# DLRM tower: reordered end of the first tile, and two features ahead of quad 5 in the second

## What was changed

ACT splits the last quad of tile 0 before the last chunk of W (chunk 26). In tile 0's gram, the sums of all eight parts stand in front of the moves on ACT and DVE, and the first half's moves stand behind the first two splits of tile 1. On PE, features of tile 0 run eight behind the transposes instead of six, so features 19 and 20 go between gram parts, and 22 and 23 move by one and two parts. In tile 1, features 12 and 13 stand in front of the transposes of quad 5, and features 18 and 19 behind the transposes of h1. One wait of ACT on its own semaphore is added (`w_hi_ready`, F).

```diff
 half_a(t, part), ACT:
                 if part == 0 and t == 0:
                     act.wait_ge(w_lo_ready, F - 2)
+                    act.wait_ge(w_hi_ready, F)
 ACT's list, tile 0:
-            for q in range(NQ):
+            for q in range(NQ - 1):
                 for c in quad_features(q):
                     split_w(c)
                 split_e(0, q)
+            split_w(F - 3)
+            split_w(F - 2)
+            split_e(0, NQ - 1)
+            split_w(F - 1)
 ACT's list, then (DVE's list gets the same with moves 2 and 3 for 0 and 1):
                 sums(u, 0, 2)
                 split_ctx(u)
+                if t == 1:
+                    sums(u, 2, GP)
+                    split_e(t, 0)
+                    move_x(u, 0, 0)
+                    split_e(t, 1)
+                    move_x(u, 0, 1)
+                else:
                 sums(u, 2, 5)
                 move_x(u, 0, 0)
                 sums(u, 5, 6)
                 move_x(u, 0, 1)
                 sums(u, 6, GP)
                 split_e(t, 0)
                 (relu_h2(u - 1) for u >= 1)
                 split_e(t, 1)
                 (both go on:) move_x(u, 1, 0) ...
 PE's list:
             for f in range(F):
                 transpose(0, f)
-                if f >= 6:
-                    embeddings_h1(0, f - 6, f - 5)
+                if f >= 8:
+                    embeddings_h1(0, f - 8, f - 7)
                 if u == 0:
                     gram(u, 0)
                     gram(u, 1)
+                    embeddings_h1(u, 19, 20)
+                    gram(u, 2)
+                    embeddings_h1(u, 20, 21)
+                    gram(u, 3)
                     embeddings_h1(u, 21, 22)
-                    gram(u, 2)
-                    gram(u, 3)
-                    embeddings_h1(u, 22, 23)
                     gram(u, 4)
                     transposes(t, 0)
                     gram(u, 5)
+                    embeddings_h1(u, 22, 23)
+                    gram(u, 6)
                     embeddings_h1(u, 23, 24)
-                    gram(u, 6)
                     gram(u, 7)
 ...
                 if t == 1:
-                    embeddings_h1(t, 13, 16)
+                    embeddings_h1(t, 12, 14)
+                    transposes(t, 5)
+                    embeddings_h1(t, 14, 16)
                     pairs_h1(u)
                     transposes(t, 6)
-                    embeddings_h1(t, 16, 20)
+                    embeddings_h1(t, 16, 18)
                     transpose_h1(u)
+                    embeddings_h1(t, 18, 20)
```

More of the change, by code:

```diff
@@ L349, in _ @@
                 split_ctx(u)
[L350 to L356, removed]
+                if t == 1:
[5 more added lines that the diff above has]
+                else:
+                    sums(u, 2, 5)
+                    move_x(u, 0, 0)
+                    sums(u, 5, 6)
+                    move_x(u, 0, 1)
+                    sums(u, 6, GP)
+                    split_e(t, 0)
                     relu_h2(u - 1)
-                split_e(t, 1)
+                    split_e(t, 1)
                 move_x(u, 1, 0)
@@ L490, in _ @@
                     nc.vector.memset(x_full, 0.0).then_inc(x_zeroed, 1)
[L491 to L497, removed]
+                if t == 1:
+                    sums(u, 2, GP)
+                    split_e(t, 0)
+                    move_x(u, 0, 2)
+                    split_e(t, 1)
+                    move_x(u, 0, 3)
+                else:
+                    sums(u, 2, 5)
+                    move_x(u, 0, 2)
+                    sums(u, 5, 6)
+                    move_x(u, 0, 3)
+                    sums(u, 6, GP)
+                    split_e(t, 0)
                     relu_h2(u - 1)
-                split_e(t, 1)
-                if u >= 1:
+                    split_e(t, 1)
                     copy_y(u - 1)
@@ L738, in _ @@
                 embeddings_h1(t, 8, 12)
[L739 to L744, removed]
                 if t == 1:
-                    embeddings_h1(t, 13, 16)
+                    embeddings_h1(t, 12, 14)
+                    transposes(t, 5)
+                    embeddings_h1(t, 14, 16)
                     pairs_h1(u)
                     transposes(t, 6)
-                    embeddings_h1(t, 16, 20)
+                    embeddings_h1(t, 16, 18)
                     transpose_h1(u)
-                elif t < NT - 1:
+                    embeddings_h1(t, 18, 20)
+                else:
+                    pairs_h1(u, 0, 3)
+                    transposes(t, 5)
+                    pairs_h1(u, 3)
+                    embeddings_h1(t, 12, 13)
+                if 1 < t < NT - 1:
                     embeddings_h1(t, 13, 16)
```

## The computation

```
e = stack([tbl_f[ids[:, f]] for f in range(27)])          # 512 x 27 x 128
z = concat([e.reshape(512, 3456), upper triangle of e @ e^T (351)])
h = concat([z, dense_ctx])                                # 512 x 3823
h = relu(h @ W_top1 + b_top1)                             # 512
h = relu(h @ W_top2 + b_top2)                             # 256
y = h @ W_top3                                            # 1
```

## Where the time went without the edit

| | |
|---|---|
| median of 3 runs | 177.21 us (177.14 to 177.88) |
| the profiled execution | 177.42 us, span 175.6 us, granted TensorE clock 1.000 |
| PE | busy 150.5 us, 86% of the span, 765 matmuls |
| PE's weight loads | 133.7 us, 76% |
| DVE | 112.3 us, 64% |
| ACT | 102.6 us, 58% |
| POOL | 106.6 us, 61% |
| the 16 DMA engines | over 90% busy up to about 31 us, 10 to 20% after it |
| POOL's indirect DMAs | 108, mean 0.951 us on POOL, median 2.6 us from issue to landing |

### Its profile

One profiled execution on the slowest core, in us unless ns is written; L12 is line 12 of the kernel. 1 busy time (PEld: TensorE's weight loads), 2 busy tenths in 40 slices (PEclk: granted clock), 3 DMA queues, 4 the chain that ended last, 5 costly groups with the idle time before them and its releaser, 6 DMA issues.

```text
span 175.6 us, 2254 instructions
## 1 busy us (share of the span) xinstructions
PE 150.5 (86%) x765; PEld 133.7 (76%) x765; DVE 112.3 (64%) x205; ACT 102.6 (58%) x196; POOL 106.6 (61%) x122
## 2 busy tenths in 40 slices
PE   0135995995778997998999999999999999999894
PEld 0013794794667996897989898999898989899892
DVE  3447999998978889124675773045866753669421
ACT  2528979595489796034699363326984624484201
POOL 4777777777777777777577777775777710033000
DMA  5999999812121212121112121212112200000000
GB/s 113 305 376 370 365 374 408 233 47 64 45 62 45 60 49 61 45 60 45 45 45 63 46 60 45 57 48 49 45 49 59 54 24 0 0 0 0 4 0 0
DMA packets 9443, 16.75 MB, mean 95 GB/s; under 512 B 3604, under 2 KB 4120, under 8 KB 9304
## 3 DMA queue, kind: packets, MB, share of 16 engines
q1 hardware_dynamic: 5976, 9.53, 16.3%
q0 software_dynamic: 3456, 7.08, 14.5%
HBM read 16.61 MB, written 0.00 MB: 95 GB/s over the span
## 4 chain that ended last, share of the span: by engine, by line
PE 56%; ACT 12%; DVE 10%; DMA 9%; issue 6%; POOL 6%; ACTq 0%; DVEq 0%
PE h_ps L573 10%; PE h_ps L574 9%; PE h_ps L575 9%; DMA rows<-in_tbl,ids_sb 8%; POOL rows L244 6%; PE gram_ps L602 5%; ACT stage_a L304 5%; PE tp_ps L552 5%; PE gram_ps L676 3%; DVE y L419 3%; PE h_ps L617 3%; PE h_ps L619 3%; PE h_ps L618 3%; ACT y L294 2%; DVE stage_a L427 2%
## 5 line engine op out<-in xcount | busy, mean ns | idle before, releaser
L244 POOL DMA_INDIRECT rows<-in_tbl,ids_sb x108 | 102.7, 951 | 36.8 <-issue 27.7
L573 PE MATMUL h_ps<-w_hi,e 128*128 128x512 f32 x108 | 53.4, 494 | 0.6 <-DVE e L407 0.6
L407 DVE TENSOR_TENSOR e<-tp_ps,e 128x512 fp32r<-128x512 f32 (+1 forms) x28 | 32.0, 1158 | 21.9 <-ACT e L276 21.4
L574 PE MATMUL h_ps<-w_lo,e 128*128 128x512 f32 x108 | 44.1, 408 | 0.0
L575 PE MATMUL h_ps<-w_hi,e 128*128 128x512 f32 x108 | 43.7, 404 | 0.0
L276 ACT ACTIVATE e<-tp_ps 128x512 fp32r<-128x512 f32 (+1 forms) x28 | 28.9, 1055 | 16.1 <-PE tp_ps L552 12.9
L552 PE MATMUL tp_ps<-ident,rows 128*128 128x128 f32 x108 | 22.3, 294 | 17.0 <-DMA rows<-in_tbl,ids_sb 16.1
L573 PEld LDWEIGHTS h_ps<-w_hi,e 128*128 128x128 f32 x108 | 32.9, 304 | 2.5 <-DVE e L407 0.9
L574 PEld LDWEIGHTS h_ps<-w_lo,e 128*128 128x128 f32 x108 | 33.9, 314 | 0.0
L575 PEld LDWEIGHTS h_ps<-w_hi,e 128*128 128x128 f32 x108 | 33.0, 305 | 0.4
L552 PEld LDWEIGHTS tp_ps<-ident,rows 128*128 128x128 f32 x108 | 14.0, 145 | 23.2 <-DMA rows<-in_tbl,ids_sb 10.3
(11 more groups left out here) (67 smaller groups left out, 133.4 us busy)
## 6 DMA issues: line engine op xcount, KB each, us to landing
stage_a<-in_W_top SPq DMA_DIRECT2D x10, 512.0 KB, 5.9
w_pairs<-in_W_pairs SPq DMA_DIRECT2D x1, 1792.0 KB, 9.3
rows<-in_tbl,ids_sb POOLq DMA_INDIRECT x108, 2.6
y<-in_W_top SPq DMA_DIRECT2D x3, 512.0 KB, 10.7
w<-in_W_top SPq DMA_DIRECT2D x1, 512.0 KB
y<-in_W_top SPq DMA_DIRECT2D x1, 256.0 KB, 4.1
out_y<-stage_a SPq DMA_DIRECT2D x4, 0.5 KB
ids_sb<-in_ids SPq DMA_DIRECT2D x1, 40.5 KB, 3.8
```

Of the source, the lines that this page charges most:

```text
L244: nc.gpsimd.indirect_dma_start(rows[:, n % RING, :], None, tables[f], bass.IndirectOffsetOnAxis(ids_sb[:, t, f:f + 1], 0)).then_inc(rows_l ...
L407: nc.vector.tensor_tensor(features(1, fs[0], fs[-1] + 1), tp_ps[k % 2][:, 0:len(fs), :], features(0, fs[0], fs[-1] + 1), ALU.subtract).the ...
L573: nc.tensor.matmul(out, hi, w_hi[:, f, :], start=f == 0, stop=False)
L574: nc.tensor.matmul(out, hi, w_lo[:, f, :], start=False, stop=False)
```

## A guess before measuring

POOL's saturated row issues were taken to bound tile 1 up to 68.07 us, PE after that. Terms of 1.41 + 0.61 + 0.08 = 2.10 us took the median from 177.21 to 175.1, range 174.5 to 176.6.

## Timing with the edit

The kernel now needs 0.78% less time.

The changed kernel takes 176.26 us (median of 20 runs, 175.09 to 177.3), the kernel before 177.63 (median of 15 of the 20 runs beside it, 177.14 to 178.04); the ratio is 0.9922, 95% interval 0.9899 to 0.9945. The other five runs of the kernel before took 181.6 to 182.4 us, and such slow runs are left out of all ratios, medians and ranges here. The change is 1.4 us less; 2.1 were forecast. The times fall into two heaps. Of the 13 runs with a granted clock of 1.00 over the whole span four lie at 175.09 to 175.31, the forecast's 175.1, and nine at 176.14 to 176.77, with none between. The profiled execution has 176.73 us and a span of 174.9, so it belongs to the upper heap.

What follows compares the result with a forecast made beforehand.

Steps and rivals of the forecast that it cites:

- POOL's dates: Tile 1: rows of features 19 and 23 cannot be transposed before 63.06 and 68.07 us, whatever PE's order.
- POOL's own step: POOL's stretch from 4.1 to 66 us: every issue follows the last after 1.25 us.
- The margin in tile 2: Quads 2 to 5 of tile 2 ask for rows 1.5 us or more after landing, so nothing is lost.
- The end of tile 0: Earlier last quad and sums bring quad 2 of tile 1 forward 2.2 us, shrinking to 0.15 at feature 19's row.
- The two features in front of quad 5: Tile 1: features 12 and 13 fill the stop before feature 23's transpose; 1.41 us leave the path behind 68.07.
- Features 18 and 19 behind the h1 transposes: Tile 1, before gram(1, 0): features cover the copies of h1, gaining 0.61 plus 0.08 us.
- The sum: 1.41 + 0.61 + 0.08 = 2.10 us, gram(1, 0) at 78.4 and the median at 175.1.
- the forecast's own range: Whole kernel: 174.7 to 175.6 us for the forecast itself, given a chance of 0.72.
- Rival 3: Rows or a PSUM buffer stop PE behind 68.07, or tile 2's rows slip: 176.6 to 177.2; chance 0.12.
- the whole range: Whole kernel: 174.5 to 176.6 us, reaching to rival 1 and the near end of rival 3.
- rival 1: Tile 1: features 12 and 13 wait 1.1 us for quad 3's low part, gain 1.0, time 176.2; chance 0.10.
- Rival 2: The clock falls in PE's new gap before feature 19's row at 63.06; 1.1 us slower, 178.2; chance 0.06.

Runs made afterwards that it cites:

- first_only: Changed kernel with PE's order in tile 1 as before, so only the end of tile 0 is changed; 177.33 us, ratio 0.9992.
- wp_psum_read: Changed kernel with VectorE's seven pair-weight subtractions reading their first operand from PSUM (meaningless low parts); 175.24 us, ratio 0.9865.
- wp_through_psum: Changed kernel with ScalarE also copying each pair-weight chunk to PSUM and VectorE subtracting from there; 175.98 us, ratio 0.991.
- wp_paced: Changed kernel with ScalarE making unread PSUM copies of each pair-weight chunk, VectorE subtracting from SBUF as before; 175.65 us, ratio 0.9878.
- second_only: Kernel before with only PE's order in tile 1 changed; ratio 0.9874, from three runs at 175.33, 175.44 and 175.8 us.
- before_psum_read: Kernel before with the seven pair-weight subtractions reading their first operand from PSUM (meaningless low parts); 177.49 us.
- fill_mixed: Changed kernel with PE's stop before feature 19's row filled by reordering, and pair-weight chunks 1, 3, 5 through PSUM; 174.68 us, ratio 0.9846.

## Looking back

### Why the prediction was right, and by how much it was not

- **POOL's dates.** Feature 19's and 23's rows as floors: right (62.98; in first_only 63.11 and 68.15). That POOL's own step is a constant that nothing in the change touches: this is the step that failed. The forecast looked at what PE asks of POOL, and counted the later subtractions of the weights only as a wait of PE's ("0.7 later"; they came 1.4 later). They also stand beside POOL, and there one of its DMAs took 4.18 us instead of 0.94.
- **The margin in tile 2** was forecast as 1.5 us or more between a row's landing and PE's asking for it. It was there (about 2 us in wp_psum_read: issued at 94.31, landed 2.5 later, used at 99.0), and too small for this: POOL came 3.1 late, and 1.1 to 1.3 of it reached the end.
- **The end of tile 0** was put at 0.15 us, which the sum leaves out, and measures 0 (first_only 0.9992), with an interval from 0.6 us less to 0.3 more.
- **The two features in front of quad 5** were put at 1.41; 1.32 by the profiles, 1.42 by the medians.
- **Features 18 and 19 behind the h1 transposes** were put at 0.69; 0.70 by the profiles.
- **The sum.** Without the hold-up the kernel takes 175.24 (wp_psum_read), in the forecast's own range. With it, the quad 6 row or a row of tile 2 takes 0.9 to 1.5 us back (the upper heap less 175.24). So the mechanism was right and a new cost of the same change was missed. Rival 3, a row stopping PE again behind 68.07, is where the loss came, by a cause that the rival did not name; it had put 1.5 us or more on it. The median of 176.26 lies outside the forecast's own range of 174.7 to 175.6. That it lies in the whole range is luck in part: it falls on rival 1's 176.2, and rival 1 is not what happened.
- **Rival 1**, features waiting for quad 3, did not happen in the profile of the changed kernel, but its mechanism did in wp_through_psum (1.05 us) and in wp_paced (0.56), both with part of tile 0 at the lower clock level.
- **Rival 2.** PE stood still 0.90 us in front of feature 19, and the stretch from 57 to 68 kept a granted clock of 1.00 in all profiles of the changed kernel. The clock fell elsewhere: between 32 and 43 us the mean is 0.84 in wp_through_psum and in second_only, and before_psum_read has 0.91 there and 0.88 up to 57. The forecast held against this rival that before's matmuls were still at 0.24 after an idle of 1.79. That was one execution. In before_psum_read, where nothing up to there differs from before, the same stop is 1.78 us long, and the matmuls behind it are at the lower level at 31.15 and back at 34.12 (a row of 0.63 is a matmul that holds PE 0.43, one of 0.40 holds it 0.24):

```profile
29.30 0.30 PE L552 MATMUL tp_ps<-ident,rows 128*128 128x128 f32 x1 [1.78 <-DMA rows<-in_tbl,ids_sb]
...
31.15 0.63 PE L574 MATMUL h_ps<-w_lo,e 128*128 128x512 f32 x1
...
34.12 0.40 PE L574 MATMUL h_ps<-w_lo,e 128*128 128x512 f32 x1
```

  The other profiles with a fall in tile 0 (second_only, wp_through_psum, wp_paced, fill_mixed) have it too behind a stop of 1.5 to 2.3 us that a row ends at 29.6 to 30.5; stops of 1.79 and 1.54 us at that place in before and wp_psum_read had none. So the rival's mechanism is real and differs between executions of the same code, and its 0.06 rested on one of them. The price was about 0.4 us: second_only's profiled execution took 175.8 against 175.33 and 175.44 at full clock. Whether running eight features behind instead of six makes a fall likelier was not tried. At the start of the kernel the lower level lasted to 23.3 in the changed kernel, where the forecast had about 24.5.
- **Slips of 0.1.** 80.43 less 2.10 is 78.3, where the forecast has 78.4, and rival 2's 177.21 and 1.1 make 178.3, where it has 178.2. Nothing hangs on either.

What stays open: in the changed kernel at full clock, 9 of 13 runs are in the upper heap. That all nine had the hold-up rests on two profiles of this kernel and on the heap's disappearance in wp_psum_read; the others were not profiled. Open too is why the DMA is kept out to the end of the seven with the new end of tile 0 and for one subtraction with the old one.

### What to carry to other kernels

Where one queue sets dates for another engine, look for its saturation in the spacing of its instructions, not in its busy share; work in front of a date is free up to the date, and gains ahead of it are worth nothing. When the queue has no slack, list everything that the change moves beside it, also what it moves only in time. And put work under a stop instead of shortening what comes before it: 1.4 us came from two matmul groups moved under a row's arrival, and 0.7 from two moved under a copy.

### What the runs showed of the hardware

A VectorE instruction with two operands in SBUF can hold up an indirect DMA on GpSimd. The mark of it is the end of the DMA: each DMA of more than 1.0 us that ran beside such subtractions, of the weights or of the pair inputs, ends 0.81 to 0.82 us after the end of one of them, in all twelve profiles that have one, short cases and long. One 128x512 subtraction cost a DMA 0.15 to 0.51 us (1.09 to 1.45 instead of 0.94). Seven back to back cost 3.1 to 3.5 us in three profiles (4.07, 4.18 and 4.46), but in two others, as close behind each other, the DMA got in after one of them. With one operand in PSUM the same seven, as long, cost nothing (0.94). The three subtractions of the pair inputs (1.2 us, both operands in SBUF) show the small version in tile 2: 1.28 us for a DMA at 100.55 beside them at 99.98 in wp_psum_read.

The Trainium skill, page "SBUF — State Buffer", section "Who interferes with whom", says that a VectorE instruction with two SBUF inputs contends with a GpSimd instruction that reads SBUF, and that a transfer "stalled" by VectorE is GpSimd kept from making its descriptors. The runs agree with the first, and show it for the instruction that makes the descriptors of a gather, whose indices are read from SBUF. The same section infers that a `tensor_tensor`, the kind of instruction that the seven are, leaves the making of descriptors alone; the 4.07 to 4.46 us say otherwise, and the measurement decides.
